# Writing out the first two steps of a two-layer transformer kernel, spreading its weight conversions, and filling three TensorE waits with unread products

**Profiler page.** How to read it: one execution, slowest core, us unless ns; L and a number is a source line. 1 busy time by engine, 2 the same in 40 slices (tenths; PEclk the granted TensorE clock), 3 DMA queues, 4 the chain that set the end, 5 groups by cost and what they waited for, 6 DMA issues and landing times.

```text
span 781.4 us, 14628 instructions
## 1 busy us (share of the span) xinstructions
PE 675.8 (86%) x5592; PEld 573.8 (73%) x5592; DVE 435.1 (56%) x854; ACT 408.4 (52%) x703; POOL 288.6 (37%) x299
## 2 busy tenths in 40 slices
PE   3569696999999998789987897898999989899977
PEld 3538374889898988688865876777787877778777
DVE  3334344555657563766763757757585866555230
ACT  1212255556566655635555466665656656656622
POOL 4110204143434342615253345644425252424333
PEclk9957576799999999979998998999999999999979
DMA  7339364444444446413232244130313222230100
GB/s 195 73 80 247 86 153 90 94 85 113 88 108 81 107 97 159 78 39 87 74 83 77 64 135 131 45 106 14 101 44 89 66 83 55 56 83 9 39 23 15
DMA packets 110248, 67.45 MB, mean 86 GB/s; under 512 B 41242, under 2 KB 108042, under 8 KB 110180
## 3 DMA queue, kind: packets, MB, share of 16 engines
q1 hardware_dynamic: 107700, 64.94, 33.8%
q10 hardware_dynamic: 2480, 1.59, 0.9%
HBM read 30.27 MB, written 7.11 MB: 48 GB/s over the span
## 4 chain that ended last, share of the span: by engine, by line
PE 47%; DVE 15%; SPq 11%; ACT 9%; POOL 8%; issue 6%; DMA 2%; ACTq 1%; POOLq 0%; DVEq 0%
PE ps L1174 10%; PE ps L1394 9%; SPq L341 6%; SPq L325 4%; PE ps L1376 4%; PE ps L1352 3%; PE ps L1218 3%; PE ps L1116 3%; DVE mx L927 3%; PE ps L1322 3%; POOL qk_row L475 2%; DVE rs L913 2%; PE ps L1289 2%; PE ps L1135 2%; PE ps L1125 2%
## 5 line engine op out<-in xcount | busy, mean ns | idle before, releaser
L467 POOL TENSOR_TENSOR g_lo<-g_y,g_hi 128x768 fp32r<-128x768 f32 x48 | 87.7, 1839 | 184.8 <-ACT g_hi L659 184.8
L1376 PE MATMUL ps<-hs,w 128*128 128x256 f32 (+1 forms) x1008 | 137.8, 293 | 7.9 <-ACT g_y L654 5.4
L1376 PEld LDWEIGHTS ps<-hs,w 128*128 128x128 f32 (+1 forms) x1008 | 128.7, 196 | 14.0 <-ACT g_y L654 8.5
L635 ACT ACTIVATE prob<-ps 128x1024 f32<-128x1024 f32 x96 | 98.5, 1026 | 72.5 <-PE ps L1314 39.9
L1394 PE MATMUL ps<-w,g_hi 128*128 128x288 f32 x576 | 126.8, 305 | 0.1
L1394 PEld LDWEIGHTS ps<-w,g_hi 128*128 128x128 f32 x576 | 94.9, 191 | 4.7 <-POOL g_lo L467 0.3
L654 ACT ACTIVATE g_y<-ps 128x256 f32<-128x256 f32 x144 | 54.7, 383 | 67.3 <-PE ps L1376 59.4
L1394 PE MATMUL ps<-w,g_lo 128*128 128x288 f32 x288 | 89.2, 310 | 0.0
L927 DVE TENSOR_REDUCE mx<-ps 128x4 f32<-128x1024 f32 x64 | 75.0, 1217 | 6.2 <-PE ps L1289 6.2
L1174 PE MATMUL ps<-wqkv,hs 128*128 128x288 f32 (+1 forms) x448 | 74.2, 318 | 2.3 <-POOL wqkv L483 2.3
L1174 PEld LDWEIGHTS ps<-wqkv,hs 128*128 128x128 f32 (+1 forms) x448 | 66.0, 203 | 6.1 <-issue 3.0
(11 more groups left out here) (133 smaller groups left out, 1189.5 us busy)
## 6 DMA issues: line engine op xcount, KB each, us to landing
stack<-qk_h SPq DMA_DIRECT2D x128, 126.0 KB
stack<-qk_l SPq DMA_DIRECT2D x64, 126.0 KB
w_raw<-in_w SPq DMA_DIRECT2D x6, 576.0 KB, 6.1
w_raw<-in_w SPq DMA_DIRECT2D x6, 432.0 KB, 5.9
xp<-in_x SPq DMA_DIRECT2D x16, 144.0 KB, 3.3
ada_w<-in_ada_w SPq DMA_DIRECT2D x8, 288.0 KB
stack<-qk_h SPq DMA_DIRECT2D x128, 18.0 KB
v_scratch<-qk_row SPq DMA_DIRECT2D x16, 144.0 KB, 2.8
```

What stands on the lines that cost most here:

```text
L467: pool.tensor_tensor(g_lo[:, 3 * j:3 * j + 3, :], g_y[:, (u + j) % 2, :, :], g_hi[:, 3 * j:3 * j + 3, :].bitcast(F32), ALU.subtract).then_ ...
L635: act.activation(prob[:, at:at + 2, :], ps[:, S0:S1 + 1, :], ACT.Exp).then_inc(exp_done, 1)
L1376: ins = pe.matmul(ps[:, (W0, W1)[m % 2], 0:TOK], w1[0:rows, b, m * P:(m + 1) * P], hs[0:rows, 1, a, :], start=(n == 0), stop=(n == len(PAS ...
```

**Timings so far.**

| | us |
|---|---|
| median of 3 runs | 786.18 (785.69 to 787.48) |
| profiled execution | 783.66 |
| its span | 781.4 |
| TensorE busy in it | 675.8 (86%) |
| ScalarE, VectorE, GpSimd busy | 408.4, 435.1, 288.6 |

**Reference program.**

```python
def block(x, c):                                   # layer 0; layer 1 has rmsnorm, tanh gates, normed q and k
    shift_a, scale_a, gate_a, shift_m, scale_m, gate_m = split(silu(c) @ ada_w + ada_b, 6)
    h = norm(x) * (1 + scale_a) + shift_a
    x = x + gate_a * attention(h, qkv_w, qkv_b, proj_w, proj_b)
    h = norm(x) * (1 + scale_m) + shift_m
    return x + gate_m * (gelu(h @ fc1_w + fc1_b) @ fc2_w + fc2_b)
```

**Change tried.** The loop now begins at step 0, and what steps -2 and -1 did is written out ahead of it, engine by engine, in another order. Unit 0's x is loaded, its statistics and norm are done before the weights arrive; unit 0's six key rows of the stack and W1 of layer 0 are issued on ScalarE's queue. Layer 1's conditioning is cut into six pieces: `load_piece(k)` brings one kind of 288 columns on SP in step k, `condition_piece` multiplies it near the end of that step (in steps 1 to 5 after the fourth block of fc1), and `piece_out` copies it away. In layer 0 Wproj is converted in step 0, W1 and W2 in step 1. W1's conversion is cut into four parts among the exponentials (steps 1 and 9), and Wproj of layer 1 is converted among the gelus of step 8. `keep_busy` issues products of ones into a PSUM bank that is written again before anyone reads it, 16, 14 and 36 of 512 columns, at three places where TensorE waits.

```diff
+            def load_piece(k):
+
+                wait(sp, ada_ps, 4 + k if k > 0 else 0)
+                at = k * ADA_KIND if k < 4 else 4 * ADA_KIND + (k - 4) * D
+                sp.dma_start(ada_piece[:, 0:2, :], A["ada_w1"][:, 0:2, at:at + D]).then_inc(piece_in, 16)
+                sp.dma_start(ada_piece[0:REM, 2, :], A["ada_w1"][0:REM, 2, at:at + D]).then_inc(piece_in, 16)
+                sp.dma_start(ada_piece[REM:REM + 1, 2, :], A["ada_b1"][0:1, at:at + D]).then_inc(piece_in, 16)
...
+                if 0 <= n < 6:
+                    load_piece(n)
+                if n == 6:
+                    store_gates(1)
                 if is_unit(R) and layer_of(R) == 0:
                     stack_rows(R, 0)
                     stack_rows(R, 1)
                     stack_tail(R)
-                if is_unit(S):
+                if n == 0:
+                    load_w2(0)
+                if is_unit(S) and S > 0:
                     load_xr(S)
...
+            load_xr(0)
+            load_wproj(0)
+            v_to_groups(1)
+            store_gates(0)
+            sp.wait_ge(gates_out, 16)
+            for n in range(0, NU + 2):
                 step(n)
...
+                if O in (0, 8):
+                    act.wait_ge(w1_in, 16 * W_DMAS * (layer_of(O) + 1))
+                    rest_high(w1_raw, 0, QKW, (3, 8)[layer_of(O)])
                 chunk(5)
                 if is_unit(S):
                     o_copy(S, 1)
+                if O in (0, 8):
+                    w1_high(0)
                 chunk(6)
                 if is_unit(O):
                     modulate(O, 1)
+                if O in (0, 8):
+                    rest_high(w1_raw, QKW, F, (4, 9)[layer_of(O)])
                 chunk(7)
...
+                        if O == 7 and m == 5:
+                            act.wait_ge(ss_done, 2 * (R - NB) + 2)
+                            blocks_high(wproj_raw, wproj, 1, wp_in, WP_DMAS, wp_hi, 7, D)
...
+                if O in (0, 8):
+                    rest_low(w1_raw, w1, 0, QKW, (3, 8)[layer_of(O)])
                 if is_unit(R):
                     h_hi(R, 0)
...
-                if O == 7:
-                    blocks_rest(wproj_raw, wproj, 7, D)
-                if O == 8:
-                    blocks_rest(w1_raw, w1, 8, F)
...
+            conditions(1)
+            order_k(0, 0)
+            order_k(0, 1)
+            for k in range(4):
+                maxima(0, k)
+            for part in range(3):
+                qk_low(1, part)
...
+            def condition_piece(k, u):
+
+                pe.wait_ge(piece_in, 48 * (k + 1))
+                pe.wait_ge(mx_done, n_chunks(u + 1))
...
+                    if 0 <= n < 6 and i == min(turn + 2, pieces - 1):
+                        condition_piece(n, X)
+
+            def keep_busy(bank, count):
+
+                for _ in range(count):
+                    pe.matmul(ps[:, bank, :], ones_r[:, :], ones_r[:, :].unsqueeze(1).to_broadcast([P, 4, P]), start=True, stop=True)
```

More of the change, by code:

```diff
@@ L225, in _, with load_ada @@
         def _(sp):
-            def load_ada(layer, part):
-                to, w, b, done = ada_w[layer], A[f"ada_w{layer}"], A[f"ada_b{layer}"], ada_in[layer][part]
+            def load_ada(part):
+                to, w, b, done = ada_w0, A["ada_w0"], A["ada_b0"], ada_in[part]
                 kinds = slice(2 * part, 2 * part + 2)
@@ L330, in stack_tail @@
                 sp.wait_ge(qkl_done, 3 * u + 3)
-                for side in range(2):
+                for side in sides:
                     for half in range(2):
@@ L517, in step @@
                         w2_low(1, c)
+                if n == 1:
+                    for c in range(3):
+                        w2_low(0, c)
                 if is_unit(O):
@@ L544, in _, with load_w1, stack_rows_k @@
         def _(act):
+            def load_w1(layer):
+                for blk, slot in ((0, 3), (1, 4), (2, 2)):
+                    act.dma_start(w1_raw[:, slot, :], A[f"w1{layer}"][:, blk, :]).then_inc(w1_in, 16)
+            def stack_rows_k(u):
+                act.wait_ge(qkh_done, 3 * u + 2)
+                act.wait_ge(qkl_done, 3 * u + 2)
+                for half in range(2):
+                    for part, tile in enumerate((qk_h, qk_l, qk_h)):
+                        to = stack[64 * half + DH * part:64 * half + DH * part + DH, 0, 1, 0:14 * P]
+                        src = tile[0:BLK, 2 * TOK:4 * TOK].rearrange("r (a f t) -> r a f t", a=2, f=2)[:, :, half, :]
+                        act.dma_start(to.rearrange("d (h a t) -> d h a t", h=7, a=2).bitcast(F32),
+                                      src.bitcast(F32)).then_inc(stacked(u)[0], 16)
             def rest_high(raw, c, end, tmp):
@@ L795, in _, with rest_low @@
         def _(dve):
+            def rest_low(raw, w, c, end, tmp):
+                dve.wait_ge(wt_done, tmp + 1)
+                dve.scalar_tensor_tensor(out=w[0:KREM, 2, c:end], in0=sq[0:KREM, 0:end - c], scalar=mask_w[0:KREM, 0:1],
+                                         in1=raw[0:KREM, 2, c:end], op0=ALU.mult, op1=ALU.add).then_inc(wr_done, 1)
             def blocks_rest(raw, w, tmp, width):
                 for c in range(0, width, QKW):
-                    end = min(c + QKW, width)
+                    rest_low(raw, w, c, min(c + QKW, width), tmp)
@@ new lines, in scale_of @@
+            def scale_of(src, layer, phase):
+                scale = mod[:, layer, 2 * phase + 1, :, :]
+                for rows, of, blks in [(slice(0, P), slice(0, P), slice(0, 2))] + [
+                        (slice(REM * r, REM * r + REM), slice(0, REM), slice(2, 3)) for r in range(3)]:
+                    if layer == 0:
+                        ins = dve.tensor_scalar(scale[rows, blks, :], src[of, blks, :], 1.0, None, ALU.add)
+                    else:
+                        ins = dve.tensor_scalar(scale[rows, blks, :], src[of, blks, :], 1.0, gains[of, phase:phase + 1],
+                                                ALU.add, ALU.mult)
+                return ins
@@ new lines, in kind_product, with gate_product @@
+            def kind_product(to, w, at):
+                for blk in range(3):
+                    for i in range(3):
+                        rows = P if i < 2 else REM + 1
+                        m = P if blk < 2 else REM
+                        ins = pe.matmul(to(m, blk), w[0:rows, i, at + blk * P:at + blk * P + m], s_c[0:rows, i, :],
+                                        start=(i == 0), stop=(i == 2))
+                return ins
+            def gate_product(to, w, at):
+                for i in range(3):
+                    rows = P if i < 2 else REM + 1
+                    ins = pe.matmul(to, s_c[0:rows, i, :], w[0:rows, i, at:at + D], start=(i == 0), stop=(i == 2))
+                return ins
```

354 lines of the change are left out of this document (189 added, 165 removed).

**After the run.** The edit saved 3.8% of the run time.

| | before | after | ratio, 95% interval |
|---|---|---|---|
| median | 785.93 us (784.98 to 787.48, 4 runs) | 758.38 us (753.32 to 759.84, 4 runs) | 0.9619 (0.9571 to 0.9668) |
| profiled execution | 783.66, span 781.4 | 757.66, span 755.4 | |

The forecast was 758 us. Within one measurement its executions differ by up to 10 us (754.59 to 764.31), which the sum of the prediction had no term for.

A forecast was written before the change was run, and what follows sets the result against it. Prediction: SP's queue binds the start and step 1, TensorE layer 0 from step 2. Gains 24.4 + 6.7 + 4.6 less 7.5 make 28.2 us: profiled 783.66 becomes 755.5, plus 2.52 for the median gives 758 us; range 745 to 771.

The forecast's parts named there:

- filler ends; first low part of unit 1: Start: third filler ends at 49 us, after unit 0's stack lands near 45; VectorE finishes unit 1's first low part at 55.
- TensorE waits for it; its product: Step 0: TensorE waits 5 to 10 us for piece 0's weights, then multiplies them in 2.5 us, with step 1 queued behind.
- unit 3's first stack transfer: Step 1, SP's queue: the first of unit 3's 24 stack transfers at 122 us against 146.44, 24.4 us gained.
- steps 8 and 9: Layer 1: conversions of projection weights and W1 moved off the path let maxima start sooner; 6.7 and 4.6 us gained.
- Each carries a piece's product in the middle of fc1, where TensorE has no room: Steps 1 to 5: each conditioning piece's product lengthens its step by 1.5 us, 7.5 us lost in all.
- theory TensorE: Follow-up forecast: piece 0's wait pushes later steps; loading it early starts step 1 near 89 us, gaining 7.5, about 751 us.
- costs nothing: Start: the first two fillers stand where TensorE waits anyway, so they add no time as long as that wait is there.
- Fillers overrunning to 60 us: Rival, start: at half clock throughout the third filler ends at 60 us, all behind moves by up to 11; 767 us, chance 0.14.
- a slower clock from the pieces in all of steps 2 to 5: Rival, steps 0 to 5: eight-column products drop the clock, each step 7.4 us longer; 802 us, chance 0.03.
- nothing at all: Rival: unit 3's stack stays where it was because of SP's queue, conversions cancel the pieces; 786 us, chance 0.02.
- The queue is shorter: Rival, SP's queue: filler ends at 45 us, W2 and gates' wait cost half, steps 1 and 2 full clock; 746 us, chance 0.22.
- the spread conversions only move the stall: Rival: ScalarE's copies delay last exponentials in steps 1 and 9, gelus wait in step 8; 11 us go, 769 us, chance 0.08.

The follow-up runs named there:

- all loads early: Changed kernel with projection weights and piece 0 loaded early and, in steps 1 to 5, residual x loaded ahead of the 24 stack transfers: 746.92 us, ratio 0.9488.
- step 2 above: Step 2 of the changed kernel with projection weights and piece 0 both loaded early, residual x still behind the stack transfers: 755.60 us, ratio 0.9611.

**Why the prediction was right in its number and wrong in some of its steps.**

By its own steps, against the profile after:

| step | forecast | measured |
|---|---|---|
| filler ends; first low part of unit 1 | 49; 55 us | 50.28; 56.29 us |
| piece 0 issued by; landed | 91.5; 94 us | 93.90; 96.69 us |
| TensorE waits for it; its product | 5 to 10; 2.5 us | 10.97; 3.53 us |
| scores of step 1 | 97.3 us | 102.05 us |
| unit 3's first stack transfer | 122 us, 24.4 gained | 128.36 us, 18.1 gained |
| start of step 2 (with piece 1) | 22.9 gained | 18.4 gained |
| pieces in steps 2 to 5 | 6.0 lost | 2.5 lost |
| step 6 | nothing | 3.9 lost |
| steps 8 and 9 | 6.7 and 4.6 gained | 7.9 and 5.9 gained |
| sum | 28.2 | 25.8 (span: 26.0) |

That the median came out at 758.38 against 758 is in part luck. Errors of 2.5 to 4.5 us in both directions met, the profiled execution was 2.2 us slower than the 755.5 forecast for it, and the median then lay 0.7 us above it and not 2.5. (A slip of the sum, 96.3 for 94 + 2.5, is 0.2 us.)

**The start: right in mechanism, 6.4 us too short.** Every wait that was named is there. On SP, 2.4 us had gathered when piece 0 was out (1.3 by the first low part, 1.1 in the queue behind it, whose 36.5 us measured 37.6), and 4.0 us came in step 1, most of it in the values, for which I took 3.8 us. They took 7.4 (115.47 to 122.90), since SP stands 5.6 us for their landing; they follow the loads of W2, which I had counted as issue alone. In three profiles of this kernel that wait is 5.4 to 5.8 us for unit 2's values and some 2 us for those of the units behind it (once 3.6), as for unit 2's before (2.2). That points to W2; a run with W2 elsewhere is not on record. On TensorE the product of piece 0 and the work after it ran at half clock (3.53 against 2.5 us, and 1.9 against 1.0 to the scores). Both ways all but met at the end: unit 3's first high part, for which the first transfer waits, was there by 127.38 us, when VectorE started on it, and SP was free at 128.25. On the way from the scores to this copy nothing waits for the residual x any longer, and TensorE starts the products for it 18.9 us after the scores (21.3 before). But ScalarE, with two copies of W1 in its row, copies the first of them 5.7 us behind their start (4.0 before), so most of the 2.6 us that I had credited was lost again. No run puts the old start back: that the gain of the start comes from the new order is read from the trace, not shown by an experiment.

**"Each carries a piece's product in the middle of fc1, where TensorE has no room": this failed.** By step the loss was 1.2, 1.4 and 0.7 us in steps 2 to 4, and step 5, which took 38.62 us before, came out 0.85 us shorter. The forecast rested on reading steps 2 to 5 as bound by TensorE because it idled only 1.2 us of 36.3. Cutting the products gave nothing back; moving the residual x made the step before 0.6 us shorter with the same work. The step of the kernel before was bound by a loop through SP's queue. That the products' size was right shows where that loop is open: step 3 is 37.29 us with pieces (all loads early) and 35.75 us without (the kernel before, same move), 1.5 us a piece. The steps of the changed kernel take 37.0 to 37.8 us in this profile: TensorE's work comes up to the loop, and the loop itself has become longer, some 19.9 to 20.9 us from the first stack issue to the residual x against 19.6; why each of these transfers is issued a little more slowly stays open.

**Piece 0's wait.** The prediction had it as the gate of step 1, which it is; but theory TensorE, that its 10.97 us could be had back by an early load, held only once the next late load (residual x) was moved too: 755.6 and 757.8 us without that (ratios 0.9611 and 0.9641), 746.92 with it (0.9488), against 758.4 to 763.4 for the changed kernel (0.9619 to 0.9716).

**Fillers.** The end was rightly placed after the stack's landing; "costs nothing" holds in the balance, not part by part. Rows of the windows where the clock falls, after:

```profile
38.00:39.00 1.00, 1.00 (x9) 0.95 (x8) 0.00 (x0) 0.00 (x0) 0.00 (x0) 0.56 1.00 230
39.00:40.00 1.00, 1.00 (x7) 0.85 (x6) 0.59 (x5) 0.00 (x0) 0.00 (x0) 0.50 1.04 381
```

TensorE is 1.00 busy, on eight-column products up to 39.26 us, as the clock goes to 1.2 GHz, and it had no gap since 31.85 us. At 11 us the clock falls on such products too, but there a wait of 2.37 us ended at 8.71, behind the first filler. The Trainium skill (TensorE: Matmul & The Clock Gate, "Why this matters for your kernels") ties such drops to idle gaps; this happens here too (the wait in step 2 above), but ahead of these rows there was no gap, and the forecast that part of the third filler runs at half clock (11.10 us for 36 products) came true.

**Steps 8 and 9: mechanism right, 2.5 us under.** The maxima now start 0.5 and 1.2 us after their scores:

```profile
407.61 0.74 PE L1390 MATMUL ps<-stack 62*128 62x256 f32 x8
408.15 2.36 DVE L1004 TENSOR_REDUCE mx<-ps 128x4 f32<-128x1024 f32 x2 [0.51 <-PE ps L1390]
...
452.05 0.74 PE L1390 MATMUL ps<-stack 62*128 62x256 f32 x8
453.20 4.60 DVE L1004 TENSOR_REDUCE mx<-ps 128x4 f32<-128x1024 f32 x4
```

In the earlier trace rows they were 7.0 and 5.9 us behind. What I had too low is the clock: 0.93 and 0.90 in these steps before, 1.00 now. With the wait gone the fall behind it is gone as well; TensorE is busy 2.1 and 3.4 us less than before, and I had credited 1.3 and 1.5 us for that.

**Rivals.** Fillers overrunning to 60 us, a slower clock from the pieces in all of steps 2 to 5 (1.00 in this profile; in each of the two later ones a single step had 0.96 and took some 2 and 3 us more) and nothing at all are ruled out by these rows. "The queue is shorter" is too: it was longer. That the spread conversions only move the stall is ruled out for layer 1 by putting them back (13.7 us).

**What to carry over.**

A step in which TensorE is busy to 97% need not be bound by it: follow one small load (here a residual x at the end of a row of 24 transfers) once around the step, and if the times add up to the step's length, the load is what binds it, until TensorE's own work does. Here moving the load took the step of the kernel before from 36.34 to 35.75 us, while cutting products gained nothing in the changed one. When the longest wait of a chain is removed, look at once for the next transfer in the same queue; here the removal paid only when both went. A wait can cost twice, where the clock falls behind it (3.44 us of waiting and then some 7 us at half clock in step 2 above), and then saves twice when it goes.

**What was not expected.**

Step 6, identical work, took 44.95 to 50.70 us in three profiles of one kernel, with the clock at 1.2 GHz for some 3 us in one and 14 us in another around the same wait of 2.34 us; the medians of the changed kernel, measured three times, lay between 758.38 and 763.36 us. An effect below some 4 us was not to be told from the median of four runs, only from the step's own rows.
